# Attention scores in fp32 on four row quarters of the array instead of bf16 parts through DRAM

### What does this kernel compute?

```python
def _layernorm(x): ...
# 1. linear attention, 16 heads of 16
q, k, v = (heads(xn @ W.T + b) for W, b in ...)       # xn = _layernorm(x)
q, k = elu(q) + 1, elu(k) + 1
num = einsum('bhsd,bhsde->bhse', q, cumsum(k[..., :, None] * v[..., None, :]))
x = x + (num / (einsum('bhsd,bhsd->bhs', q, cumsum(k)) + 1e-6)) @ Wo.T + bo
# 2. cross attention over ctx, 16 heads of 16
logits = einsum('bhqd,bhkd->bhqk', q, k) / 4           # q from _layernorm(x), k and v from ctx
x = x + einsum('bhqk,bhkd->bhqd', softmax(logits), v)
# 3. feed-forward on _layernorm(x)
h = silu(tlin(x, w1)) * tlin(x, w2)                    # 256 -> 1024
h = gelu(tlin(h, h1)); h = gelu(tlin(h, h2))           # 1024 -> 1024, twice
x = x + tlin(h, w3)                                    # 1024 -> 256
```

### What was edited?

The four scratch tensors' parts, their stores and loads are gone. q and k stay as projected, head h at rows 16h of the transposed tile, in fp32. A quarter of 32 rows holds two heads; k is written twice, each time with the other head's rows multiplied by zero, and a matmul on one quarter (`tile_position`) gives one head's scores. The four quarters write four banks, so one step makes all 16 heads of a sequence. The maximum is subtracted by a matmul of ones against the turned maxima, two rows in each quarter, accumulated with the scores. All eight banks are one pool for attention and feed-forward, a step is placed later in TensorE's order while its banks are nominally in use, and the nominal times are other ones.

```diff
-    FF0 = 112
+    FF0 = 84
-    EARLY = ((-0.02, 0.98), (31.83, 1), (62.07, 1.25), (106, 1.9))
-    STRETCH = 1.9
+    EARLY = ((0, 1.15), (28, 1), (66, 1.3), (110, 1.91))
+    STRETCH = 2.2
...
-            fb, pool = bank[0:4], bank[4:8]
-            NP = len(pool)
...
-            NL, NX = 3, 3
+            NL, NX = 4, 4
...
-                def store_parts(name, g, parts):
-                def load_rows(name, g, b, rows, last):
-                def third(name, g, whole, parts):
-                def second_part(name, g, rest, parts):
...
                     elif step == "xq":
-                        first_part_psum("xq", g, xq_psum, qp, "q")
+                        eng.wait_ge(xq_psum, g + 1)
+                        wait_count(eng, x_s, GB * g)
+                        eng.activation(xqf[:, :, :], halves(pbank(step, g)), ACT.Copy).then_inc(xq_done, 1)
                     elif step == "xk":
-                        first_part_psum("xk", g, xk_psum, kp, "k")
+                        eng.wait_ge(xk_psum, g + 1)
+                        wait_count(eng, x_s, GB * g)
+                        for e in range(2):
+                            eng.activation(xkz[:, e, :, :], halves(pbank(step, g)), ACT.Copy, scale=head_mask[e]).then_inc(xk_done, 1)
...
+                    elif step == "k_heads":
+                        eng.wait_ge(k_done, C * g + C)
+                        wait_count(eng, lin_s, GB * g)
+                        for e in range(2):
+                            eng.tensor_scalar(kz[:, e, :, :], kf[:, :, :], head_mask[e], None, ALU.mult).then_inc(kz_done, 1)
...
-                def scores(step, g, n, stationary, moving, rows, done):
-                    b, h = n // 4, 4 * (n % 4)
-                    wait_pbank(eng, step, g, n)
-                    for j in range(4):
-                        mm = eng.matmul(pbank(step, g, n)[:, j * S:(j + 1) * S], stationary[0:rows, b, h + j, :],
-                                        moving[0:rows, b, h + j, :], start=True, stop=True)
+                def scores(step, g, b, stationary, moving, done, shifted=False):
+                    for r in range(4):
+                        wait_pbank(eng, step, g, 4 * b + r)
+                    if shifted:
+                        for r in range(4):
+                            eng.matmul(pbank(step, g, 4 * b + r)[:, :], onesb[32 * r:32 * r + 2, :], shiftT[32 * r:32 * r + 2, b, :],
+                                       start=True, stop=False, tile_position=(32 * r, 0))
+                    for m in range(C):
+                        for e in range(2):
+                            for r in range(4):
+                                j = 2 * m + e
+                                rows = slice(32 * r, 32 * r + 32)
+                                mm = eng.matmul(pbank(step, g, 4 * b + r)[:, j * S:(j + 1) * S], stationary(rows, e, m, b),
+                                                moving(rows, e, m, b), start=not shifted, stop=not shifted or j == 3, tile_position=(32 * r, 0))
                     mm.then_inc(done, 1)
...
                     elif step == "shift":
-                        eng.transpose(pbank(step, g, n)[0:32, 0:S // 2].bitcast(BF16),
-                                      nshift[:, n, :, :].rearrange("p a h -> p (a h)"), identb[:, :]).then_inc(sh_psum, 1)
+                        for j in range(4):
+                            mm = eng.transpose(pbank(step, g, n)[:, j * S // 2:(j + 1) * S // 2].bitcast(BF16), nshift[:, n, j, :], identb[:, :])
+                        mm.then_inc(sh_psum, 1)
```

More of the change, by code:

```diff
@@ L64, in decoder_layer_program @@
[L64 to L68, removed]
+        steady("load_x", sync=-21.29)
+        steady("ln1_stats", vector=-14.57, gpsimd=-14.11)
+        steady("ln1", vector=-10.72)
+        steady("ln1T", tensor=-9.02, scalar=-8.85)
+        steady("q", tensor=-8.4, scalar=-6.79, vector=-5.28)
+        steady("k", tensor=-5.41, scalar=-4.5, vector=-3.74)
@@ L83, in decoder_layer_program @@
[L83 to L89, removed]
+            u = 7.2 + 5.4 * b
+            steady("lin_turn", b, tensor=u - 0.33, vector=u - 0.03)
@@ L90, in decoder_layer_program @@
+            steady("o_turn", b, tensor=u + 1.41, scalar=u + 2)
+            steady("project", b, tensor=u + 3.54, vector=u + 4.38, gpsimd=u + 3.93)
+            steady("ln2", b, vector=u + 6.1)
+        steady("ln2T", tensor=18.75, scalar=19.89)
+        steady("xq", tensor=20.91, scalar=22.32)
+        steady("xk", tensor=16.95, scalar=17.71)
+        steady("xv", tensor=12.26, scalar=18.48)
         for b in range(GB):
-            steady("xq_rows", b, sync=45.09 + .1 * b)
-            steady("xk_rows", b, sync=28.35 + .1 * b)
+            steady("max", b, tensor=23.14 + 2 * b)
+            steady("x_scores", b, tensor=29.34 + 3 * b)
@@ L101, in decoder_layer_program @@
         for b in range(GB):
[L102 to L110, removed]
+            u = 27.6 + 3.21 * b
+            steady("shift", b, vector=u - 0.34, tensor=u + 0.29, scalar=u + 0.9)
@@ L111, in decoder_layer_program @@
+            u = 34.4 + 7.19 * b
+            steady("x_turn", b, tensor=u - 0.09, vector=u - 0.4, gpsimd=u + 0.29)
+            steady("ln3", b, vector=u + 3.82)
+    exps = sorted(entry[0] for entry in engines["scalar"] if entry[1] in ("q", "k", "x_exp"))
     stretches = []
@@ L216, in decoder_layer_program @@
             ident, causal = cst[:, 0:128], cst[:, 128:256]
+            head_mask = [cst[:, 256 + e:257 + e] for e in range(2)]
             bq1, bk1 = (sb(n, [P, C]) for n in ("bq1", "bk1"))
@@ L268, in decoder_layer_program @@
             xq_psum, xk_psum = sem("xq_psum"), sem("xk_psum")
[L269 to L272, removed]
+            kz_done, xq_done, xk_done = sem("kz_done"), sem("xq_done"), sem("xk_done")
             v_psum, v_done, xv_psum, xv_done = sem("v_psum"), sem("v_done"), sem("xv_psum"), sem("xv_done")
@@ new lines, in release @@
+            def release(step, g, n):
+                if step in ("q", "k"):
+                    return ("vector", step, 0), (q_done, k_done)[step == "k"], C * g + C
+                if step == "xk":
+                    return ("scalar", step, 0), xk_done, 2 * g + 2
+                if step == "gate":
+                    return ("vector", "gated", n // 2), (gate_mul, gate_full)[n % 2], KH * g + n // 2 + 1
+                if step == "hidden":
+                    return ("scalar", "gelu", n), h_hi, 2 * KH * g + n + 1
+                engine, reader, s, per = {
+                    "ln1T": ("scalar", "ln1T", xn1T_done, 1), "v": ("vector", "v", v_done, 1), "xv": ("scalar", "xv", xv_done, 1),
+                    "ln2T": ("scalar", "ln2T", xn2T_done, 1), "xq": ("scalar", "xq", xq_done, 1),
+                    "lin_turn": ("vector", "lin_turn", divided[0], GB), "o_turn": ("scalar", "o_turn", oT_done, GB),
+                    "project": ("vector", "project", x1_done, GB), "shift": ("scalar", "shift", sh_done, GB),
+                    "x_turn": ("vector", "x_turn", divided[1], GB), "x2T": ("scalar", "x2T", x2T_done, 1),
+                    "xn3T": ("vector", "xn3T", in_done, 1), "lin_scores": ("scalar", "lin_copy", lin_c, NU),
+                    "max": ("vector", "max_of", max_done, NU), "x_scores": ("scalar", "x_exp", x_e, NU),
+                    "lin_sums": ("scalar", "lin_out", sums_done[0], NU // 2), "x_sums": ("scalar", "x_out", sums_done[1], NU // 2),
+                    "w3": ("vector", "out", o_done, C)}[step]
+                return (engine, reader, n), s, per * g + n + 1
@@ new lines, in decoder_layer_program @@
+            free_at, last_use, place, use_before = [-1e9] * 8, [None] * 8, {}, {}
+            pending, program["tensor"] = program["tensor"][::-1], []
+            while pending:
+                t, step, g, n = pending.pop()
+                if step in ("hidden", "w3"):
+                    uses = [n // 4] if n % 4 == 0 else []
+                elif step in ("lin_scores", "max", "x_scores"):
+                    uses = range(4 * n, 4 * n + 4)
+                else:
+                    uses = [n]
+                taken = sorted(range(8), key=lambda j: free_at[j])[0:len(uses)]
+                if uses and free_at[taken[-1]] > t:
+                    t = free_at[taken[-1]]
+                    j = len(pending)
+                    while j > 0 and pending[j - 1][0] <= t:
+                        j -= 1
+                    pending.insert(j, (t, step, g, n))
+                    continue
+                program["tensor"].append((t, step, g, n))
+                for j, u in zip(taken, uses):
+                    place[step, g, u], use_before[step, g, u] = j, last_use[j]
+                    (engine, reader, m), _, _ = release(step, g, u)
+                    free_at[j], last_use[j] = nominal[engine][reader, g, m], (step, g, u)
@@ L315, in pbank, with wait_freed @@
+            def wait_freed(eng, step, g, n):
+                _, s, count = release(step, g, n)
```

(96 more changed lines are left out.)

265 lines of the change are left out of this document (89 added, 176 removed).

### What does the profiler show before the change?

One profiled execution on the slowest core, in us unless ns is written; L12 is line 12 of the kernel. 1 busy time (PEld: TensorE's weight loads), 2 busy tenths in 40 slices (PEclk: granted clock), 3 DMA queues, 4 the chain that ended last, 5 costly groups with the idle time before them and its releaser, 6 DMA issues.

```text
span 1245.0 us, 21774 instructions
## 1 busy us (share of the span) xinstructions
PE 1138.8 (91%) x7906; PEld 886.1 (71%) x7906; DVE 655.4 (53%) x1414; ACT 664.3 (53%) x1170; POOL 409.1 (33%) x440
## 2 busy tenths in 40 slices
PE   2755869999899999999999998999999999999997
PEld 2543656877678776777778776787778777787786
DVE  3434545545655666655655566455666556444411
ACT  2433435647556555747557564656557464545432
POOL 1542425332451416223351414424261323400300
PEclk8788889999999999999999999999999999999999
DMA  6358586873946567582856558384665739453642
GB/s 162 103 115 220 180 225 183 253 234 93 288 161 196 153 202 206 157 246 81 265 176 196 160 167 266 115 225 140 211 201 170 203 109 282 148 170 96 210 149 85
DMA packets 133212, 224.18 MB, mean 180 GB/s; under 512 B 15216, under 2 KB 79856, under 8 KB 133104
## 3 DMA queue, kind: packets, MB, share of 16 engines
q1 hardware_dynamic: 128560, 210.97, 57.3%
q10 hardware_dynamic: 4544, 11.80, 3.2%
HBM read 180.51 MB, written 53.48 MB: 188 GB/s over the span
## 4 chain that ended last, share of the span: by engine, by line
PE 75%; DMA 11%; DVE 4%; ACT 3%; SPq 2%; issue 2%; POOL 1%; ACTq 0%; POOLq 0%
PE bank L1002 38%; PE bank L846 8%; PE bank L882 7%; PE bank L866 6%; DMA rows_scratch<-qp 5%; PE bank L984 4%; DMA xqs<-rows_scratch 4%; PE bank L1017 3%; PE bank L874 2%; DMA weight_ring<-weights_scratch 2%; PE bank L934 2%; PE bank L855 2%; PE bank L838 1%; SPq L388 1%; POOL qp L491 1%
## 5 line engine op out<-in xcount | busy, mean ns | idle before, releaser
L1002 PE MATMUL bank<-hidden_a,weight_ring 128*128 128x512 f32 x1024 | 275.3, 408 | 0.5 <-ACT hidden_b L667 0.5
L1002 PE MATMUL bank<-hidden_b,weight_ring 128*128 128x512 f32 x1024 | 271.8, 404 | 0.0
L505 POOL TENSOR_TENSOR att_l<-att_l,cst 128x512 f32<-128x512 f32 x128 | 168.4, 1317 | 226.5 <-ACT att_l L598 226.5
L1002 PEld LDWEIGHTS bank<-hidden_a,weight_ring 128*128 128x128 f32 x1024 | 183.4, 188 | 40.8 <-issue 8.8
L1002 PEld LDWEIGHTS bank<-hidden_b,weight_ring 128*128 128x128 f32 x1024 | 182.3, 188 | 39.0 <-issue 7.9
L661 ACT ACTIVATE hidden_full<-bank,columns_sb 128x512 f32<-128x512 f32 x128 | 88.8, 694 | 111.8 <-PE bank L1002 111.2
L984 PE MATMUL bank<-hidden_b,weight_ring 128*128 128x512 f32 x512 | 136.7, 410 | 9.7 <-DVE hidden_full L800 8.1
L598 ACT ACTIVATE att_l<-bank 128x512 f32<-128x512 f32 x128 | 76.0, 598 | 94.8 <-PE bank L882 90.8
L984 PEld LDWEIGHTS bank<-hidden_b,weight_ring 128*128 128x128 f32 x512 | 94.6, 192 | 29.9 <-issue 10.5
L772 DVE TENSOR_REDUCE mx<-bank 128x4 f32<-128x512 f32 x128 | 84.7, 684 | 47.5 <-PE bank L882 46.7
L632 ACT ACTIVATE att_x<-bank 128x512 f32<-128x512 f32 x128 | 76.4, 598 | 58.5 <-PE bank L882 56.6
(11 more groups left out here) (105 smaller groups left out, 1886.6 us busy)
## 6 DMA issues: line engine op xcount, KB each, us to landing
weight_ring<-weights_scratch SPq DMA_DIRECT2D x160, 512.0 KB, 4.6
rows_scratch<-qp SPq DMA_DIRECT2D x32, 384.0 KB, 2.8
rows_scratch<-kp SPq DMA_DIRECT2D x32, 384.0 KB, 4.1
ks<-rows_scratch SPq DMA_DIRECT2D x64, 128.0 KB, 5.3
xks<-rows_scratch SPq DMA_DIRECT2D x64, 128.0 KB, 2.6
weights_scratch<-in_h ACTq DMA_DIRECT2D x16, 512.0 KB, 4.8
xn3T_scratch<-hidden_b SPq DMA_DIRECT2D x16, 512.0 KB, 5.2
weight_bits<-in_h SPq DMA_DIRECT2D x32, 256.0 KB, 4.3
```

The lines of the kernel that those rows point to most:

```text
L505: eng.tensor_tensor(slot, slot, causal.rearrange("p (o s) -> p o s", o=1).broadcast_to([P, 4, S]), ALU.mult)\
L1002: mm = eng.matmul(fb[n % 4][:, :], ring[:, slot, kk * P:(kk + 1) * P], src[:, part, kk, :], start=(kk == 0 and part == 0), stop=(kk == KH ...
```

### How fast was the old version?

| What | Value |
|---|---|
| Time, median of three | 1246.91 us (1246.67 to 1248.2) |
| The profiled execution | 1246.86 us, its span 1245.0 us |
| TensorE matmuls busy | 1138.8 us (91%) |
| VectorE busy | 655.4 us (53%) |
| ScalarE busy | 664.3 us (53%) |
| GpSimd busy | 409.1 us (33%) |
| TensorE busy from 411 to 548 us | 133.15 of 137 us |
| First feed-forward matmul, last one's end | 167.55 us, 1238.2 us |
| Bytes moved by DMA | 224.18 MB |

### What was predicted before the run?

The prediction took TensorE to bound the kernel, though idle about 60 us in the start. It summed 1247 - 22 (start) - 8 (later turns) + 10 (TensorE's work) = 1227 us and predicted 1226 us, range 1190 to 1257.

### What happened to the run time?

The edit saved 4.6% of the run time.

| | Before | After |
|---|---|---|
| Time, median | 1247.56 us (4 runs) | 1189.44 us (4 runs, 1188.21 to 1195.79) |
| Ratio, 95% interval | | 0.9543 [0.9508, 0.9579], faster |
| Span of the profiled execution | 1245.0 us | 1187.1 us |
| TensorE busy | 1138.8 us | 1139.9 us |
| TensorE idle (span less busy) | 106.2 us | 47.2 us |

What follows compares the result with a forecast made beforehand.

Steps and rivals of the forecast that it cites:

- The start: Before the feed-forward fills TensorE: of about 60 us idle, 22 us go; the rest stays for each group's chain.
- Later turns: Feed-forward turns after the start: the few microseconds lost per turn shrink, 8 us in all, with less ScalarE, VectorE, GpSimd work.
- TensorE's work: TensorE over the whole kernel: about 18 us of added work, less perhaps 8 us for fewer feed-forward interruptions, 10 us more.
- a new block of 32 fp32 records with its switch: Scores after the change: 1.3 us plus 0.1 us for the switch per block, 134 us for 96 blocks.
- an old block of four bf16 matmuls: Scores before the change: 0.33 us per block with the switch, 127 us for 384 blocks.
- The shift matmuls and the added transposes: Added TensorE work: 32 sets of shift matmuls and three transposes, each about 0.35 us, 11 us.
- The rest of TensorE's work: TensorE's work on the feed-forward: perhaps 8 us less, for fewer interruptions.
- The other side: Scores: row quarters do not overlap, about 60 ns a record, 58 us more, near 1285 us; chance of slower 0.18.

### Why the prediction missed the time

The forecast was 1226 us within 1190 to 1257; the measured time was 1189.44 us. The direction and the place, idle time of TensorE ahead of the scores, were right. Two terms of the sum were too small, and one was too large.

**The main cause.** The kernel is faster since q and k no longer travel through DRAM. With the stores and loads of their bf16 rows left out alone, in the old order and with bf16 scores of a fixed tile, the time fell to 0.9548 of before; the whole change gave 0.9543. All else in the change cancels: with the bf16 parts left out as well the ratio was 0.9391, the change with its scores in bf16 stood at 0.9105, and its fp32 passes bring it back up to 0.9543.

**The start: 22 us of idle time were forecast to go, 28.9 went** (65.0 to 36.1 us ahead of the first feed-forward matmul). The size was a little low.

**Later turns: 8 us were forecast, 30.3 us went** (34.6 to 4.3 us of TensorE's idle time once the feed-forward runs). This is the step that failed. The prediction treated the trip through DRAM as a latency in front of the scores in the start, and expected the later turns, nearly full at 133 of 137 us, to gain only from less work on ScalarE, VectorE and GpSimd. But some 4 us a turn, over eight turns, are 30 us, and most of it was the trip. The later idle time was 34.6 us before, 21.1 us with the rows still sent but waited for by nobody, 11.7 us with the trip left out, and 11.5 us with the bf16 parts left out too, so the lighter engines gave 0.2 us there. They helped in the start instead, by 12.4 us (42.4 to 30.0). The first of these steps is the scores' own wait for rows, which had been 12.3 us. The second is the wait for VectorE's gated tiles, 9.6 us: ScalarE stood 39.7 us until stores had landed, before it could overwrite a part, and VectorE stood behind it. The last 7 us, down to the change's 4.3, came with the rest of the change, its new order and shared banks among it; the wait for the weight ring fell only there, from 6.3 to 0.7 us.

**What the trip cost besides its own wait.** With the rows sent but not waited for the ratio was 0.9803, with the transfers left out 0.9548. The 34 us between are 16 us of waiting for the context's load in the start, the 9.6 us for the gated tiles, and 7.4 us less busy time of TensorE for the same records, half of it in the start, where the granted clock was 0.89 in place of 0.83. The context's load was late since it stood behind row transfers in the in-order SyncE queue: the first was issued at 29.3 us with the transfers there and at 9.0 us without. The weight ring's loads landed slower (4.6 us with the transfers, 3.4 us without), but TensorE waited no longer for them, 6.1 us against 6.3. Other transfers of as many bytes, put back without waits on computed data, gave 0.9731; as they came in 2.4 times as many packets, this does not tell the price of the bytes in the trip itself.

**TensorE's work: 10 us more were forecast, 1.1 us more were measured.** Two prices in this term were off and cancelled, which was luck. The forecast took 1.4 us for a new block of 32 fp32 records with its switch, 134 us in all; from each block's start to the next start they took 104 us over the trace, 1.08 us each. It took 0.33 us for an old block of four bf16 matmuls, from one that stood ahead of sums on column quarters, 127 us in all; the 384 old blocks took 100 us. Elsewhere in the kernel before they took 0.23 and 0.20 us:

```profile
557.14 0.40 PE L882 MATMUL bank<-qs,ks 96*128 96x128 bf16 x4
557.37 0.39 PE L882 MATMUL bank<-xks,xqs 96*128 96x128 bf16 x4
557.57 1.17 PE L1002 MATMUL bank<-hidden_b,weight_ring 128*128 128x512 f32 x4
```

So the scores gained 4 us and not 7. The shift matmuls and the added transposes came out as forecast, 11 us. The rest of TensorE's work, forecast to take 8 us less, took some 14 us less; 13.9 us went in the old order already, with trip and parts left out and the same records (1138.8 to 1124.9 us), while the granted clock rose from 0.83 to 0.91 in the start and from 0.99 to 1.00 later.

That fp32 has a price was right: the same order in bf16 took 0.32 us a block, and the time was some 50 us lower. The Trainium skill, in FP8 and Floating Point Precision, section TensorE Precision Notes, says that true fp32 takes four passes through the array; a block's 0.99 us against 0.32 us is 3.1 times here, so four passes cost somewhat less than four times the bf16 block.

**The other side, near 1285 us if the quarters' records came one after another at 60 ns each, did not happen.** In the change they took 31 ns each. With neighbours on the same quarter, the same 32 records took 2.64 us in place of 0.99 us, 83 ns each, and the kernel 1370.31 us (one run). So quarters overlap by a factor of 2.7. The Trainium skill, in TensorE: Matmul & The Clock Gate, section Measured speedup vs the span model, gives 3.07 times for four row tiles at 512 columns; the trace has fp32 records of 128 columns and comes out a little below.

**What stays open.** The shares of the new order, the eight shared banks and the quarters themselves in the 2.9 points between 0.9391 and 0.9105 were not measured one by one. How much of the context's delay in the start is the queue standing still, how much the 190 us of issuing the rows' 448 loads, and how much slower landing (6.9 us against 3.9) was not separated either.

### What carries over to other kernels?

Cost a trip through DRAM three times over: the wait of its reader, the loads that stand behind it in an in-order queue, and the engines that can't overwrite a tile until its store has landed. Transfers that land slower cost nothing by themselves while nobody waits longer for them. A few idle microseconds in each of many turns are worth a row of their own in the sum, with their releasers, even at 97% busy: here they were half of the idle time that went. Take the price of a block from several of its neighbourhoods, as one next to a change of tiling can cost nearly half as much again. Small contractions in fp32 on four row quarters are only cheap where neighbours in the order stand on different quarters, and they still paid 0.7 us a block for the precision.

### What did the runs show of the hardware that was not expected?

- 32 fp32 records of 32 rows, 128 weight columns and 128 moving columns took 0.99 us with the quarters alternating and 2.64 us with one quarter after the other: 31 and 83 ns a record.
- The sums on four column quarters took 0.58 us for 16 fp32 records, 36 ns a record. Row quarters with weights four times as wide were not slower.
- A bf16 block of 16 matmuls on row quarters took 0.32 us. Four bf16 matmuls of 96 rows, in the kernel before, took 0.33 us ahead of a block on column quarters and 0.20 to 0.23 us elsewhere.
- In the kernel before, the weight ring's loads of 512 KB landed in 4.6 us; with the 75.6 MB of rows gone in 3.4 us, though DMA engines were busy only 61% of the span before. TensorE's wait for them did not fall by that (6.1 us with the rows sent and unread, 6.3 us without them).
- Issuing is work for the queue: the rows' 448 loads took SyncE 190 us to issue, 0.42 us each, and 349 us, 0.78 us each, when their pieces were made smaller.
